# One clip per step over all four heads' attention weights, in place of one per pair of heads

### What is the reference?

```python
scores = jnp.einsum('bhqd,bhkd->bhqk', Q, K)          # Q, K: [1, 16, 2048, 12]
scores = jnp.clip(scores, -80.0, 80.0)
causal = jnp.tril(jnp.ones((S, S), dtype=bool))
scores = jnp.where(causal, scores, -jnp.inf)
weights = jax.nn.softmax(scores / jnp.sqrt(jnp.float32(d_qk)), axis=-1)
attn = jnp.einsum('bhqk,bhkd->bhqd', weights, V)
```

### Which lines change?

`clip` no longer takes a half: one call handles all four heads of a step, after both exponentials, and `clip_done` counts steps and not halves.

```diff
-            def clip(q, s, half):
+            def clip(q, s):
                 t, nth, kb, c0 = STEPS[s]
-                dve.wait_ge(exp_done, q * (2 * NSTEP) + (2 * s + half + 1))
-                p = p_sb[:, s % PBUF, 2 * half:2 * half + 2, :]
+                dve.wait_ge(exp_done, q * (2 * NSTEP) + (2 * s + 2))
+                p = p_sb[:, s % PBUF, :, :]
                 if kb < NB * t:
                     i = dve.tensor_scalar(p, p, LO, HI, ALU.max, ALU.min)
                 else:
                     d = p[:, :, c0:c0 + 128]
-                    i = dve.scalar_tensor_tensor(d, d, LO, msk[:].unsqueeze(1).to_broadcast([128, 2, 128]), ALU.max, ALU.min)
+                    i = dve.scalar_tensor_tensor(d, d, LO, msk[:].unsqueeze(1).to_broadcast([128, 4, 128]), ALU.max, ALU.min)
                     if c0 + 128 < TILE:
                         r = p[:, :, c0 + 128:]
                         i = dve.tensor_scalar(r, r, LO, HI, ALU.max, ALU.min)
...
             def vector_step(q, s):
                 t, nth, kb, c0 = STEPS[s]
-                for half in range(2):
-                    clip(q, s, half)
+                clip(q, s)
...
             def weigh(q, s):
-                pe.wait_ge(clip_done, q * (2 * NSTEP) + (2 * s + 2))
+                pe.wait_ge(clip_done, q * NSTEP + (s + 1))
```

### What does the profiler show before the change?

One profiled execution on the slowest core, in us unless ns is written; L12 is line 12 of the kernel. 1 busy time (PEld: TensorE's weight loads), 2 busy tenths in 40 slices (PEclk: granted clock), 3 DMA queues, 4 the chain that ended last, 5 costly groups with the idle time before them and its releaser, 6 DMA issues. The chain is left out here.

```text
span 444.9 us, 8087 instructions
## 1 busy us (share of the span) xinstructions
PE 393.1 (88%) x2554; PEld 173.5 (39%) x2554; DVE 355.2 (80%) x791; ACT 330.3 (74%) x436; POOL 150.0 (34%) x181
## 2 busy tenths in 40 slices
PE   4867999998999998999998999979877989999980
PEld 3543233222333222333232333223224667777750
DVE  3788688889988889988889998798846897959533
ACT  1446699999899999899999898957546644665550
POOL 3147520144510135510134400044346750728230
PEclk9998599999999999999999999988879999999996
DMA  5148989544410112410111300000000000000000
GB/s 142 29 107 229 258 234 304 180 124 126 109 35 0 35 35 60 117 35 0 35 35 48 94 0 1 1 1 2 0 3 0 1 1 1 24 1 24 2 24 24
DMA packets 18822, 27.62 MB, mean 62 GB/s; under 512 B 4420, under 2 KB 10052, under 8 KB 18788
## 3 DMA queue, kind: packets, MB, share of 16 engines
q0 software_dynamic: 7472, 15.48, 13.3%
q1 hardware_dynamic: 11324, 11.81, 9.0%
HBM read 19.93 MB, written 7.34 MB: 61 GB/s over the span
## 5 line engine op out<-in xcount | busy, mean ns | idle before, releaser
L603 ACT ACTIVATE p_sb<-ps 128x1024 f32<-128x1024 f32 (+3 forms) x320 | 258.3, 924 | 30.0 <-PE ps L1009 29.1
L769 DVE TENSOR_SCALAR p_sb<-p_sb 128x1024 f32<-128x1024 f32 x192 | 135.3, 720 | 28.5 <-ACT p_sb L603 27.6
L1028 PE MATMUL ps<-p_sb,v_quad 128*9 128x512 f32 (+3 forms) x1280 | 153.2, 552 | 4.2 <-DVE p_sb L769 4.0
L1009 PE MATMUL ps<-q_st,k_st 48*128 48x512 f32 (+3 forms) x640 | 125.3, 445 | 11.7 <-ACT p_sb L603 9.6
L1009 PEld LDWEIGHTS ps<-q_st,k_st 48*128 48x128 f32 x640 | 55.0, 190 | 132.3 <-ACT p_sb L603 120.6
L441 POOL TENSOR_TENSOR rstd<-var_eps,neg_half 128x4 f32<-128x4 f32 x16 | 20.1, 1254 | 119.0 <-DVE var_eps L679 118.9
L773 DVE SCALAR_TENSOR_TENSOR p_sb<-p_sb,msk 128x256 f32<-128x256 f32 x128 | 55.1, 440 | 5.5 <-ACT p_sb L603 5.1
L455 POOL DMA_DIRECT2D k_st<-k_parts x64 | 41.0, 648 | 53.3 <-PE ps L1009 49.0
L447 POOL DMA_DIRECT2D q_st<-q_parts x32 | 21.3, 691 | 81.1 <-PE ps L1009 67.8
L658 ACT ACTIVATE gf<-ps,sc_sb 128x512 f32<-128x512 f32 x32 | 22.0, 689 | 34.8 <-PE ps L1104 34.8
L776 DVE TENSOR_SCALAR p_sb<-p_sb 128x768 f32<-128x768 f32 (+2 forms) x96 | 40.5, 422 | 0.0
(11 more groups left out here) (115 smaller groups left out, 390.2 us busy)
## 6 DMA issues: line engine op xcount, KB each, us to landing
k_st<-k_parts POOLq DMA_DIRECT2D x64, 96.0 KB, 2.6
q_st<-q_parts POOLq DMA_DIRECT2D x32, 192.0 KB, 3.8
q_parts<-part SPq DMA_DIRECT2D x32, 64.0 KB
k_parts<-part SPq DMA_DIRECT2D x32, 64.0 KB
w_hi<-in_h POOLq DMA_DIRECT2D x1, 2048.0 KB, 14.0
w_all<-in_h SPq DMA_DIRECT2D x1, 2048.0 KB, 14.2
x_sb<-in_x SPq DMA_DIRECT2D x4, 256.0 KB, 4.3
q_parts<-part SPq DMA_DIRECT2D x32, 32.0 KB
```

The source lines that it names most:

```text
L603: act.activation(p_sb[:, s % PBUF, 2 * half:2 * half + 2, c0:], ps[:, slot:slot + 2, c0:], ACT.Exp, scale=SCALE).then_inc(exp_done, 1)
L769: i = dve.tensor_scalar(p, p, LO, HI, ALU.max, ALU.min)
L1009: i = pe.matmul(ps[:, 2 * SLOT[h] + j, c0:], k_st[rows, kb // NB, key:key + 128], q_st[rows, t, half * TILE + c0:(half + 1) * TILE], start ...
L1028: i = pe.matmul(ps[32 * j:32 * j + VW, B_ACC + t % 2, c0:], v_quad[:, kb, j, :], p_sb[:, s % PBUF, 2 * (j % 2) + j // 2, c0:], start=(nth ...
```

### What were the times without the change?

| | |
|---|---|
| median of 3 runs | 446.11 us (445.54 to 446.48) |
| profiled execution: its own time | 446.65 us |
| profiled execution: span | 444.9 us |
| PE (TensorE matmul) busy | 393.1 us, 88% |
| DVE (VectorE) busy | 355.2 us, 80%, 791 instructions |
| ACT (ScalarE) busy | 330.3 us, 74% |
| POOL (GpSimd) busy | 150.0 us, 34% |
| mean granted TensorE clock | 0.956 of full speed |

### What happened to the run time?

Slower: a run takes 1.0% more time than it did.

The changed kernel takes 450.01 us (median of 4 runs, 448.63 to 450.24) against 445.93 us before in the same runs (445.54 to 446.48): a ratio of 1.010, 95% interval 1.0064 to 1.0135. It is slower by 4.1 us. The profiled execution took 448.63 us, the lowest of the four, with a span of 446.8 us, so the traces show less than the full difference: 1.9 us (444.9 to 446.8 us of span).

What follows compares the result with a forecast made beforehand. The prediction took ScalarE's exponentials to set the pace in the attention steps. From 446.1 us it added 2.0 for later clips at tile edges and took off 1.3 in the last quad: 446.8 us, 8 times in 10 between 443.3 and 449.5.

Steps and rivals of the forecast that it cites:

- ScalarE sets the pace, and what VectorE saves is off the path: Attention steps: ScalarE's exponentials, busy 258.3 us, wait only 30.0 us; VectorE's savings count only where its lateness reaches ScalarE through TensorE.
- some 20 had been estimated: VectorE's clips: about 0.1 us saved per merged pair, some 20 us of busy time, nearly none on the path.
- The merged clip is late by about 0.5 us and TensorE's order passes that on: After a step's last exponential: about 1.2 us of clipping instead of 0.72, so the weighing is released about 0.5 us later.
- 0.5 us a quad, plus 2 us: Tile edges: 0.2 us more ScalarE waiting at two or three places a quad, so 0.5 us a quad, 2 us added.
- The wait of 1.23 us: ScalarE's existing wait at a tile's edge, where exponentials are short and VectorE copies the accumulator; 0.2 us more expected there.
- TensorE's slack should hide that: Full steps: the weighing's release about 0.5 us later should be hidden by TensorE's slack.
- Merged clips take off 0.1 to 0.3 us per step of such a queue, perhaps 1.3 us: Last quad, VectorE behind, four clips in 5.18 us beside GpSimd: merging gives back perhaps 1.3 us over its few places.
- The strongest way to the other side: ScalarE's 30.0 us of waits are mostly VectorE's backlog; a tenth goes, kernel 443.5 us; faster by over 0.2%: chance 0.32.

### Why the direction was right and the size wrong

The forecast was 446.8 us with a range to 449.5; the kernel takes 450.01 us. Slower was the likeliest of three outcomes in the forecast (0.43), but the figure was a loss of 0.7 us and not of 4.1. The main cause is lateness: a merged clip cannot begin before the second exponential of its step, TensorE gets the clipped weights later, and the first three quads lost 1.1, 2.1 and 2.2 us.

**ScalarE sets the pace, and what VectorE saves is off the path: right for the first three quads.** VectorE's busy time fell by 21.6 us (some 20 had been estimated), and quads two and three, where little else runs, became longer. The prediction counted as many second parts of masked steps saved as clips; there are 48 beside 160 clips, so the 21.6 us came from 208 instructions, 0.1 us each. The saving per merged pair differs by place. By the means of the profile a merged clip takes 1250 ns where two of 720 ns stood; in a queue the saving is small, since four short ones took 2.49 us and two merged ones 2.39.

**The merged clip is late by about 0.5 us and TensorE's order passes that on: right mechanism, and the main cause of the measured outcome.** The first half's clip used to run under the second half's exponential. With nothing changed but that both short clips wait for both exponentials, the kernel took 464.9 us against 444.3, so lateness alone, with short instructions, costs even more than the change.

**"0.5 us a quad, plus 2 us": this is the step that failed.** The two middle quads lost 2.1 and 2.2 us. The prediction expected the loss at two or three edges of a tile, 0.2 us each, where VectorE also copies the accumulator. The wait of 1.23 us that it pointed at did not move (1.24), but the steps behind the copy did cost, about 1.0 us in the second quad at four places. The other 1.1 us stands for a term that was put at nothing: full steps were taken as safe ("TensorE's slack should hide that"). Of it 0.8 us falls at the narrowest steps of two tiles, where a kernel with only the full steps merged loses 1.0 us and one with only the masked steps merged nothing. TensorE weighs the values of a full step just when ScalarE is in a short one, and it has no slack there: at the narrowest step of the fourth tile the weighing waited for the clip already before the change, 0.21 us, and 0.68 us after it, and ScalarE then 1.10 us and not 0.64. With only the full steps merged the middle quads lose 1.6 us, with only the masked ones 1.1 to 1.2.

**"Merged clips take off 0.1 to 0.3 us per step of such a queue, perhaps 1.3 us": the place was right, the reason wrong, the size too small.** The last quad gave back 2.9 us, its own lateness included. With the clips merged from its eighth step on and nowhere else, it is 4.6 us shorter, and the kernel takes 440.1 us against 444.3. It is not the clip's fixed cost. It is GpSimd: four short clips took 5.18 us while three of its tensor operations ran beside them. As two merged ones the same columns took 2.35 us, and GpSimd waited (2.81 us for an operation that took 1.40). With GpSimd's subtraction and multiplication in the last quad's layer norm cut to 8 columns for three tiles, which leaves that norm undone, the last quad took 72.1 us with pairs and 72.5 us with merged clips, and the kernel 439.0 and 438.8 us.

The Trainium skill, page "SBUF — State Buffer", section "Who interferes with whom", says that VectorE in a two-port mode, which `tensor_scalar` can enter, and GpSimd contend for one pair of ports, and that whoever issues first has it for the whole instruction while the other blocks. The traces agree: before, three clips in a row took 1.45 to 1.76 us and not 0.62 (a queue without GpSimd), each ending 0.55 us after the GpSimd operation beside it, and after, GpSimd was the one that waited. By that rule an instruction twice as long has half as many moments at which it can lose the pair. No run tests this reading by itself, and longer clips were blocked too: two later merged ones took 2.11 and 2.30 us, where 1.23 is usual.

**The strongest way to the other side**, that the 30.0 us of waits were mostly VectorE's backlog and a tenth would go, held in the last quad alone. In the middle quads less work on VectorE came with longer waits of ScalarE.

What stays open: the sum of the stages in the one profiled execution is +1.9 us where the medians differ by 4.1, and that execution was the lowest of four; the profiled execution before was 0.7 us above its median as well. Where the 1.4 us between that execution and a typical run of the changed kernel lie, no trace shows. First quads of equal instructions differed by up to 2.7 us between kernels (74.8 to 77.5), so the 1.1 us of the first quad is less sure than the loss of the middle ones. How much each tenth of lateness costs a quad was not measured: with both short clips made to wait, a lateness of about the same size cost 4.8 and 6.1 us in the middle quads, and why it cost twice as much and more was not pursued. Whether the length of the merged instruction adds to the loss was not tested apart from its lateness, and a weighing three steps behind the scores, which might hide it, was not tried.

### What carries over to other kernels?

Merging two instructions that wait for two producers in turn delays the first half to the second producer; ask what the consumer's engine has in its queue behind that wait, at the shortest steps and not at the average ones. An engine with idle time is not an engine with slack: here 21.6 us of work less on VectorE came with 4.1 us more for the kernel. Where a VectorE queue runs beside GpSimd's tensor operations, look at the mean of one instruction in that stretch; if it doubles, as here (0.62 to 1.3 us), fewer and longer VectorE instructions in that stretch alone, or less GpSimd work at that time, are what to try.

### What was new about the hardware?

Short fp32 clips (128x1024, in SBUF) took 1.45 to 1.76 us each beside GpSimd's tensor operations and 0.62 us in a queue without them. The side that loses changed at this place when the clips were merged: with 128x2048 clips two took 2.35 us, while GpSimd's power function on 128x4 went from 1.40 to 2.81 us and its 128x512 subtraction from 1.05 to 1.92 us. At later places merged clips lost as well (2.11 and 2.30 us, where 1.23 is usual). Cutting two of GpSimd's operations (1.05 and 1.37 us before) for three tiles took 6.8 us off the kernel (445.9 to 439.0), in which GpSimd is busy for only 34% of the span.
